# Graph aggregation: search in blocks of 4 edges, another plan of windows, additions moved to VectorE, more edges gathered

## The edit

Edge blocks of the search hold 4 edges instead of 16, and a window may start at every fourth edge. The plan of windows weighs a pass with other constants (85 + 86 per node of width, was 195 + 92). A search range no longer is the same for all 128 windows of a group: it starts `step` further on for every window. The first 410 chunks are counted, was 440, and 215 gathered, was 185. VectorE adds gathered rows to edge rows, not GpSimd. Early chunks are marked 32 nodes wide instead of 64. The buffers of edge rows for gathered chunks go from 10 to 8, those of gathered rows from 3 to 5, and the timetable has other constants.

```diff
-CROWS = 88
-FINE = 16
+CROWS = 82
+FINE = 4
@@ plan: runs() allows a mean that rarely exceeds P * t - (FINE - 1)
-            cost = sum(t * (195 + 92 * w) for t in ts) / nodes
+            cost = sum(t * (85 + 86 * w) for t in ts) / nodes
...
-        low, high = windows[g * P][0], windows[min(at, g * P + P) - 1][0]
-        a = math.floor((before(low) - 5.5 * spread(before(low))) / FINE) - 1
-        b = math.ceil((before(high) + 5.5 * spread(before(high))) / FINE) + 1
-        ranges.append((max(0, a), min(counted // FINE, b)))
+        starts = [before(b) for b, _, _ in windows[g * P:g * P + P]]
+        low = [math.floor((e - 5.5 * spread(e)) / FINE) - 1 for e in starts]
+        high = [math.ceil((e + 5.5 * spread(e)) / FINE) + 1 for e in starts]
+        best = None
+        for step in range(counted // FINE // P):
+            first = min(a - p * step for p, a in enumerate(low))
+            length = max(a - p * step for p, a in enumerate(high)) - first
+            if best is None or length < best.length:
+                best = Range(first, step, length)
+        ranges.append(best)
...
+def narrow_chunks(n_nodes, n_edges, chunk, wide, most):
...
+        node = math.ceil(n_nodes * ((at + 5.5 * math.sqrt(at * (1 - at / n_edges))) / n_edges) ** 2)
+        mean = before(node + wide) - before(node + 1)
+        tail = mean - chunk
+        if tail <= 0 or math.exp(-tail * tail / (2 * mean)) > RARE:
+            break
...
@@ timeline
-    cost = [x.n * (195 + 92 * x.width) + 500 for x in slots]
+    cost = [x.n * (85 + 86 * x.width) + 200 for x in slots]
-    FIRST, LAST = 90.0, 36.0 + 7.4 * gathered + 1.4 * groups
+    FIRST, LAST = 90.0, 36.0 + 6.7 * gathered + 1.4 * groups
-    jobs = [(36.0 + chunk * (k + 1.4) + 6.0, "gather", k) for k in range(gathered)]
+    jobs = [(36.0 + chunk * (k + 1) + 5.0, "gather", k) for k in range(gathered)]
@@ build
-    width_of = lambda kind, i: WIN
+    SLIM = WIN // 2
+    NARROW_ROWS = narrow_chunks(N, E, CHUNK, SLIM, CCH) // TILES
+    width_of = lambda kind, i: SLIM if kind == "count" and i < NARROW_ROWS * TILES else WIN
-    GSLOTS, XSLOTS, CSLOTS = 10, 3, 6
+    GSLOTS, XSLOTS, CSLOTS = 8, 5, 6
@@ GpSimd
-            def mix(k):
...
-                    if j == 1 and k:
-                        mix(k - 1)
...
-            mix(GCH - 1)
@@ VectorE
+                nc.vector.scalar_tensor_tensor(out=begins[g % 2][:, :], in0=row_at[:, :], scalar=float(x.step),
+                                               in1=run_t[:, g:g + 1], op0=ALU.mult, op1=ALU.add).then_inc(slanted, 1)
...
+            def mix(k):
+                s, t = k % GSLOTS, k % XSLOTS
+                dve.wait_ge(gin[s], 16 * (k // GSLOTS + 1))
+                dve.wait_ge(gathered[t], 16 * TILES * (k // XSLOTS + 1))
+                to = gmsg[:, s * TILES * D:(s + 1) * TILES * D]
+                nc.vector.tensor_tensor(to, to, xmsg[:, t * TILES * D:(t + 1) * TILES * D], ALU.add).then_inc(mixed, 1)
...
-                    onehot[place % OSLOTS][:, :].rearrange("p (j n) -> p j n", j=TILES),
-                    node_ps.unsqueeze(1).broadcast_to([P, TILES, WIN]),
-                    rel_t[:, c * TILES:(c + 1) * TILES].unsqueeze(2).broadcast_to([P, TILES, WIN]),
+                    onehot[place % OSLOTS][:, 0:TILES * w].rearrange("p (j n) -> p j n", j=TILES),
+                    node_ps[:, 0:w].unsqueeze(1).broadcast_to([P, TILES, w]),
+                    rel_t[:, c * TILES:(c + 1) * TILES].unsqueeze(2).broadcast_to([P, TILES, w]),
...
             for s in range(NS + 1):
                 for place, kind, i in JOBS_AT[s]:
                     mark(place, kind, i)
+                    if kind == "gather":
+                        mix(i)
```

More of the change, by code:

```diff
@@ L19 @@
 Piece = namedtuple("Piece", "unit at cols opens closes")
+Range = namedtuple("Range", "first step length")
 def rare_above(mean, cap):
@@ L86, in plan @@
     for g in range(groups):
-        low, high = windows[g * P][0], windows[min(at, g * P + P) - 1][0]
-        a = math.floor((before(low) - 5.5 * spread(before(low))) / FINE) - 1
-        b = math.ceil((before(high) + 5.5 * spread(before(high))) / FINE) + 1
-        ranges.append((max(0, a), min(counted // FINE, b)))
-    return units, slots, windows, ranges
+        starts = [before(b) for b, _, _ in windows[g * P:g * P + P]]
[8 more added lines that the diff above has]
+        ranges.append(best)
+    return units, slots, windows, ranges
+def narrow_chunks(n_nodes, n_edges, chunk, wide, most):
+    before = lambda n: n_edges * math.sqrt(min(n, n_nodes) / n_nodes)
+    count = 0
+    while count < most:
+        at = chunk * (count + 1)
+        node = math.ceil(n_nodes * ((at + 5.5 * math.sqrt(at * (1 - at / n_edges))) / n_edges) ** 2)
[3 more added lines that the diff above has]
+            break
+        count += 1
+    return count
 def within(value, top):
@@ L165, in build @@
     assert UNITS[-1].first + UNITS[-1].nodes <= N and BLOCKS >= 4 and GROUPS <= P
-    SPAN = max(b - a for a, b in RANGES)
+    SPAN = max(x.length for x in RANGES)
+    in_rows = lambda n: -(-max(1, n) // 16) * 16
+    FRONT = in_rows(-min(x.first for x in RANGES))
+    BACK = in_rows(max(x.first + (P - 1) * x.step + x.length for x in RANGES) - CFINE)
     REC = 3 * FINE
     RUN = P // FINE
-    PAD = max(0, max(RANGES[r // P][1] + RUN * j + RUN for r, (_, _, j) in enumerate(WINDOWS)) - CFINE)
-    assert PAD <= 5 * P
+    nth = [j for _, _, j in WINDOWS] + [WINDOWS[-1][2]] * (GROUPS * P - len(WINDOWS))
+    PAD = max(RANGES[r // P].first + r % P * RANGES[r // P].step + RANGES[r // P].length + RUN * (j + 1) for r, j in enumerate(nth))
+    PAD = -(-(PAD - CFINE) // P)
+    assert 0 < PAD <= RUN and max(FRONT, BACK) <= 160 * P
     DENSE = [u for u, x in enumerate(UNITS) if max(x.passes) * P > TOP]
@@ L219, in build @@
     out_v = out[0:(HI - 1) * P, :].rearrange("(h p) f -> p h f", p=P)
-    record_dram = nc.dram_tensor("edge_records", (CFINE + PAD, REC), i16, kind="Internal").ap()
-    most_dram = nc.dram_tensor("fine_most", (CFINE,), i16, kind="Internal").ap()
+    record_dram = nc.dram_tensor("edge_records", (CFINE + PAD * P, REC), i16, kind="Internal").ap()
+    most_dram = nc.dram_tensor("fine_most", (FRONT + CFINE + BACK,), i16, kind="Internal").ap()
     chunk_dram = nc.dram_tensor("chunk_rows", (2, NCH), i32, kind="Internal").ap()
@@ L242, in build @@
         degrees = sb("degrees", [P, BLOCKS])
-        over = sb("over", [P, len(DENSE)])
+        over = sb("over", [P, len(DENSE) + TILES])
         rel_t = sb("rel_t", [P, NCH * TILES], i16)
@@ L263, in build @@
         run_t = sb("run_t", [P, GROUPS])
+        row_at = sb("row_at", [P, 1])
+        begins = [sb(f"begins{k}", [P, 1]) for k in range(2)]
         sums = sb("sums", [P, XC])
@@ L289, in build @@
         record_out = counts[0][0:CROWS, 0:FINES * REC].bitcast(f32).rearrange("t (b k) -> t b k", k=REC // 2)
-        pad_out = onehot[0][:, 0:5 * REC // 2]
+        pad_out = onehot[0][:, 0:PAD * REC // 2]
+        front_out, back_out = (oh_lo[1 + k][0:16, 0:n // 16].bitcast(i16) for k, n in enumerate((FRONT, BACK)))
         node_list, run_list = (counts[1][0:1, k * LIST:(k + 1) * LIST].bitcast(i16) for k in range(2))
@@ L326, in build @@
                                                                sem("records_made"), sem("chunk_made"))
-        src_copied = sem("src_copied")
+        src_copied, wide_seen = sem("src_copied"), sem("wide_seen")
         turned = {n: sem(f"turned_{n}") for n in ("idx", "rel")}
@@ L331, in build @@
                                                                 sem("chunk_rows_in"))
+        ends_made, slanted = sem("ends_made"), sem("slanted")
         x_pad, x_ones = sem("x_pad"), sem("x_ones")
@@ L335, in build @@
         b2_parted, b2_rest = sem("b2_parted"), sem("b2_rest")
-        agg_zeroed, degrees_zeroed = sem("agg_zeroed"), sem("degrees_zeroed")
+        agg_zeroed, degrees_zeroed, over_zeroed = sem("agg_zeroed"), sem("degrees_zeroed"), sem("over_zeroed")
         most_in = [sem("most_in0"), sem("most_in1")]
@@ L418, in load_most @@
             def load_most(g):
-                a, b = RANGES[g]
+                x = RANGES[g]
                 if g >= 2:
                     sp.wait_ge(searched, g - 1)
-                sp.dma_start(most_b[g % 2][:, 0:b - a],
-                             most_dram[a:b].rearrange("(o n) -> o n", o=1).broadcast_to([P, b - a])).then_inc(most_in[g % 2], 16)
+                sp.dma_start(most_b[g % 2][:, 0:x.length],
+                             bass.AP(most_dram.tensor, FRONT + x.first, [[x.step, P], [1, x.length]])).then_inc(most_in[g % 2], 16)
             for k in range(4):
@@ L430, in _ @@
             sp.wait_ge(consts_made, 1)
-            sp.dma_start(record_dram[CFINE:CFINE + PAD, :].rearrange("(a b) k -> a (b k)", b=1),
-                         pad_out[0:PAD, 0:REC // 2].bitcast(i16)).then_inc(records_out, 16)
```

(36 more changed lines are left out.)

## What the kernel has to compute

```python
def _L0_gnn_ref(node_feat, edge_feat, src, dst, W1, b1, W2, b2):
    msg = node_feat[src] + edge_feat
    agg = jax.ops.segment_sum(msg, dst, num_segments=node_feat.shape[0])
    h = jax.nn.relu(agg @ W1 + b1)
    return h @ W2 + b2
x = _layernorm(x + _L0_gnn_ref(x, edge_attr_64, src, dst, W1, b1, W2, b2), axis=-1)
```

## Where the time went without the edit

| | |
|---|---|
| median of 3 runs | 1706.98 us |
| the profiled execution | 1705.19 us, span 1703.1 us |
| TensorE busy (matmul), whole span | 1472.2 us (86%) |
| VectorE busy, whole span | 1356.6 us (80%) |
| ScalarE busy, whole span | 901.4 us (53%) |
| GpSimd busy, whole span | 1136.8 us (67%) |
| 1000 to 1300 us: TensorE, VectorE, ScalarE, GpSimd | 288.0, 244.5, 188.0, 200.2 us |
| 1550 to 1703 us: the same | 137.5, 47.5, 46.7, 18.4 us |
| chain that ended last | TensorE 59%, VectorE 20%, issue 12% |

### Profiler output for the unedited kernel

One profiled execution on the slowest core, in us unless ns is written; L12 is line 12 of the kernel. 1 busy time (PEld: TensorE's weight loads), 2 busy tenths in 40 slices (PEclk: granted clock), 3 DMA queues, 4 the chain that ended last, 5 costly groups with the idle time before them and its releaser, 6 DMA issues.

```text
span 1703.1 us, 45021 instructions
## 1 busy us (share of the span) xinstructions
PE 1472.2 (86%) x16343; PEld 1241.7 (73%) x16344; DVE 1356.6 (80%) x3465; ACT 901.4 (53%) x1918; POOL 1136.8 (67%) x1226
## 2 busy tenths in 40 slices
PE   1156788989899898999999899999999989999997
PEld 1145567678888787777777788888889878888554
DVE  4469999999998888899899878887878877885233
ACT  1044456674565565544445466666566655664242
POOL 9688777877777778577677676676566666762011
PEclk8567999999999999999999999999999999999655
DMA  2833444434444333343333333333333333321122
GB/s 93 193 80 99 112 109 109 106 101 107 108 109 108 98 106 95 95 104 103 98 103 98 94 94 88 95 90 88 87 94 88 97 77 88 95 70 24 32 62 58
DMA packets 156588, 159.97 MB, mean 94 GB/s; under 512 B 52433, under 2 KB 140657, under 8 KB 156035
## 3 DMA queue, kind: packets, MB, share of 16 engines
q1 hardware_dynamic: 125045, 123.22, 25.2%
q0 software_dynamic: 31328, 33.91, 10.6%
HBM read 152.08 MB, written 4.93 MB: 92 GB/s over the span
## 4 chain that ended last, share of the span: by engine, by line
PE 59%; DVE 20%; issue 12%; ACT 3%; POOL 2%; DVEq 2%; DMA 1%; SPq 1%; POOLq 0%
PE sums_ps L1059 19%; PE counted_ps L1043 16%; PE chunk_ps L1027 15%; DVE oh_key L854 8%; DVE oh_lo L850 5%; DVE onehot L812 3%; PE counted_ps L1126 3%; PE chunk_ps L1140 3%; POOL counts L520 2%; ACT counts L662 2%; PE turn_ps L1071 2%; DVE lists L834 2%; DVE less_b L773 1%; DVEq L826 1%; PE chunk_ps L1136 1%
## 5 line engine op out<-in xcount | busy, mean ns | idle before, releaser
L550 POOL DMA_INDIRECT xmsg<-in_x,idx_t x925 | 889.1, 961 | 257.3 <-issue 238.2
L662 ACT CAST counts<-counted_ps 128x392 bf16<-128x392 f32 (+2 forms) x1513 | 732.0, 540 | 566.8 <-PE counted_ps L1043 549.8
L1043 PE MATMUL counted_ps<-oh_key,oh_lo 128*128 128x196 bf16 (+3 forms) x4482 | 546.4, 250 | 98.6 <-DVE oh_key L854 80.3
L854 DVE TENSOR_TENSOR oh_key<-counted_ps,tables 128x980 bf16<-128x980 f16 (+4 forms) x940 | 570.6, 607 | 0.0
L1059 PE MATMUL sums_ps<-x_parts,counts 128*128 128x193 bf16 (+4 forms) x4900 | 545.6, 250 | 0.1
L1059 PEld LDWEIGHTS sums_ps<-x_parts,counts 128*128 128x128 bf16 (+4 forms) x4900 | 440.1, 107 | 39.4 <-issue 2.6
L850 DVE TENSOR_TENSOR oh_lo<-counted_ps,tables 128x640 bf16<-128x640 f16 (+5 forms) x940 | 430.1, 458 | 27.3 <-PE counted_ps L1043 25.1
L1043 PEld LDWEIGHTS counted_ps<-oh_key,oh_lo 128*128 128x128 bf16 x4482 | 315.1, 99 | 182.8 <-DVE oh_key L854 115.0
L1027 PE MATMUL chunk_ps<-onehot,cmsg 128*64 128x64 f32 x4400 | 326.0, 227 | 12.6 <-DVE lists L834 11.8
L1027 PEld LDWEIGHTS chunk_ps<-onehot,cmsg 128*64 128x64 f32 x4400 | 287.2, 141 | 46.0 <-issue 38.5
L812 DVE TENSOR_TENSOR onehot<-counted_ps,rel_t 128x320 f32<-128x320 f32 x625 | 294.9, 472 | 0.2 <-issue 0.2
(11 more groups left out here) (94 smaller groups left out, 514.7 us busy)
## 6 DMA issues: line engine op xcount, KB each, us to landing
cmsg<-in_edge_attr SPq DMA_DIRECT2D x440, 160.0 KB
gmsg<-in_edge_attr SPq DMA_DIRECT2D x185, 160.0 KB
xmsg<-in_x,idx_t POOLq DMA_INDIRECT x925
x_parts<-in_x SPq DMA_DIRECT2D x12, 256.0 KB, 3.4
out_nodes<-x_parts SPq DMA_DIRECT2D x12, 256.0 KB, 2.6
edge_records<-counts SPq DMA_DIRECT2D x1, 1650.0 KB
lists<-in_src SPq DMA_DIRECT2D x1, 1562.5 KB
lists<-in_dst SPq DMA_DIRECT2D x1, 1562.5 KB
```

The source lines that it names most:

```text
L550: pool.indirect_dma_start(xmsg[:, at * D:(at + 1) * D], None, x, bass.IndirectOffsetOnAxis(ap=idx_t[:, of:of + 1], axis=0)).then_inc(gathe ...
L662: nc.scalar.copy(to, ps.rearrange("p (n h) -> p h n", h=HI)).then_inc(unit_kept, 1)
L854: nc.vector.tensor_tensor(oh_key[s % RING][:, 0:n * w].rearrange("p (k n o) -> p k n o", k=n, o=2), key_ps[:, 0:w].rearrange("p (n o) -> p ...
L1043: mm = nc.tensor.matmul(unit_ps[u % BANKS][:, col:col + slot.key_cols], oh_lo[s % RING][:, n * P:(n + 1) * P], oh_key[s % RING][:, n * slo ...
```

## Timing with the edit

Run time went down by 3.0%.

| | before | changed |
|---|---|---|
| median | 1706.98 us | 1654.31 us (3 runs, 1652.52 to 1654.74) |
| ratio to before, 95% interval | | 0.9695 [0.9679, 0.9711] |
| profiled span | 1703.1 us | 1652.9 us |
| busy TensorE, VectorE | 1472.2, 1356.6 us | 1358.2, 1220.2 us |
| busy ScalarE, GpSimd | 901.4, 1136.8 us | 780.1, 1123.4 us |

What follows compares the result with a forecast made beforehand. TensorE and VectorE, tied in order, bound the kernel before; GpSimd's gather issue would become the floor. 1,424 + 35 waits + 25 last chunk and sums + 117 last stage gave about 1,600; predicted 1,603 us, range 1,565 to 1,660.

Steps and rivals of the forecast that it cites:

- a floor by GpSimd: In the gathering stretch: GpSimd issuing gathers, one every 1.25 us, becomes the new limit at 1,424 us.
- the sum over GpSimd's time: Whole kernel: 1,424 us for GpSimd's gathers plus 35, 25 and 117 gives about 1,600 us.
- The loads: GpSimd's gather row: 215 gathered chunks at 6.23 us and 34 loads at 1.25 us, after 42 us.
- The waits: GpSimd's row: some waiting for VectorE's run_at stays, taken as 35 us, against 145 us before.
- The end: Last stage, from 1587 us to the end of the kernel before: stays at 117 us.
- The room left on the other engines: Stretch from 90 to 1560 us: TensorE about -230 us, VectorE about -160 net; alone they could end near 1,350.
- the counting matmuls: TensorE: counting matmuls become narrower and save 90 us.
- the multiplications: TensorE: six node blocks fewer save 60 us.
- the half-width chunk products: TensorE: chunk products of half the width save 80 us.
- VectorE's terms: VectorE: oh_key -155 of 571 us, oh_lo -45, marks -60 of 295, 215 additions about +100; net about -160.
- The strongest way to the other side: Additions on VectorE wait for each gather, TensorE behind: 1.1 us unhidden for each of 215, about 1,725 us; slower 0.04.

Runs made afterwards that it cites:

- run 13: Not a label, but part of "that last run 13% of all matmuls": the changed kernel with half of the multiplications left out on TensorE; 1645.11 us.

## Review

### Why the direction and the floor were right, and half of the gain was missing

**What set the time.** The measured gain of 52.7 us comes from a shift of work between engines: GpSimd gives up the addition of gathered rows, which VectorE takes, and issues the gathers of 30 more chunks (215 where it had 185), which TensorE and VectorE need not count any more. Both halves are needed. With the addition back on GpSimd the kernel took 1788.7 us; with the split put back to 185 gathered chunks and all the rest of the change kept it took 1705.4 us, no better than before (0.999 [0.9978, 1.0002]). The finer search brings nothing measurable here: with search blocks of 16 edges instead of 4 the kernel took 1653.3 us against 1654.3 us. The half-width marks, the plan's weights, the buffers and the timetable were not put back one by one, so whether the shift needs them is not shown.

**The forecast of a floor by GpSimd was right.** The prediction said that GpSimd's issue of gathers, 1.25 us each, would become the limit. It issues 1,110 indirect loads from 42 to 1504 us and waits only 57 us of that, 15 of them near the end for a result of VectorE. With every fifth gather left out the kernel fell to 1585.8 us; with 2,000 matmuls taken from TensorE it fell only to 1645.1 us. A load that GpSimd issues earlier or not at all shortens the kernel; work taken from TensorE hardly does.

**The step that failed is the sum over GpSimd's time.** The forecast was 1,603 us, the kernel took 1654.3 us. The sum read: 42 us until the first load, 1,382 us of loads, 35 of waits, 25 for the last chunk and sums, 117 for the last stage, about 1,600 us. Measured: 42 + 1,406 + 57 + 25.5 + 123 = 1653 us. Three terms were too small:

- The loads, by 24 us. The sum took 1.246 us for each, as in one clean stretch of the timeline; over the whole row they take 1.266 us (965 ns of busy time in the mean, where the clean stretch has 940 to 960). The mean on the page of before, 961 ns, was there to be used. The trace shows where the long loads stand: beside f32 additions and subtractions on VectorE. Two loads lasted 6.65 and 6.81 us, each beside two large subtractions; this is the first pair of lines:

```profile
136.06 6.75 DVE L908 TENSOR_TENSOR counts<-counts,x_parts 128x3136 f32<-128x3136 f32 x2
```

```profile
136.97 6.65 POOL L590 DMA_INDIRECT xmsg<-in_x,idx_t  x1 [0.30 <-issue]
```

  The kernel before has two such loads too (6.99 and 6.84 us). New are the short ones: 235 loads run beside one of the moved additions and take 986 ns in the mean, the others but for the two long ones 944 ns. That is 10 us in all. 50 loads last over 1.0 us; with the additions put back on GpSimd 4 do. So moving the addition to VectorE has a price on GpSimd's side that the prediction put at nothing. What in the chip ties the two engines together here, no run shows.
- The waits, by 22 us, and nearly all of that is a start 20 us later, which the prediction did not see. The table of edge records is stored in 82 rows instead of 88. The first search load stands behind that store, and the search started at 84.8 us instead of 65.3 us. With the table stored as 80 and 2 rows, the search started at 62.6 us, GpSimd's waits were 31 us and the kernel took 1634.8 us. From 72 to 79.2 us the DMA engines moved 0.39 MB, 20 rows of 19,200 bytes, with 12.5% of the time of 16 engines: the store ran on two of them, 0.72 us a row, and 41 rows in a row are 29.5 us. The Trainium skill has the rule for it, in DMA: Bandwidth & Descriptors, "Why a DMA increments its semaphore by 16 and not by 1": a transfer is dealt to the largest number of engines up to 16 that divides its outer size. By that rule 82 rows go to 2 engines, 88 to 11 and 80 to 16. For the 82 rows the trace agrees (the 12.5% above); for 88 and 80 no trace here counts the engines, and only the earlier start of the search fits.
- The end, by 6 us. They lie behind the last store in the chain of waits, as the kernel before and the changed kernel show it:

```profile
1696.19 2.60 DMA out_nodes<-x_parts
```

```profile
1639.75 2.60 DMA out_nodes<-x_parts
```

  From there it is 4.3 us to the end of the span before and 10.5 us after. With every fifth gather left out it is 5.9 us, so it varies among kernels with the same last stage. Its cause is open.

**The room left on the other engines was overrated, which the floor hid.** The prediction gave TensorE 230 us less work and an end of its stretch near 1,350 us. TensorE's busy time fell by 114 us, and with every fifth gather left out, so that GpSimd hardly was a limit, the stretch still ended at 1,461 us. By instruction groups, whose times overlap one another, the counting matmuls fell by 122 us (forecast -90) and the multiplications by 87 (-60, for six node blocks; it was seven). The term that failed is the half-width chunk products, forecast at -80 us: all chunk products together rose by 20 us. First the group of the kernel before, with 64 columns, then that of the changed kernel with 32, and two chunks in a row at 32 and at 64 columns in the changed kernel:

```profile
L1027 PE MATMUL chunk_ps<-onehot,cmsg 128*64 128x64 f32 x4400 | 326.0, 227 | 12.6 <-DVE lists L834 11.8
```

```profile
L1075 PE MATMUL chunk_ps<-onehot,cmsg 128*64 128x32 f32 x3800 | 289.2, 230 | 7.5 <-DVE lists L879 7.2 <-DVE onehot L857 0.2
```

```profile
1200.91 1.35 PE L1075 MATMUL chunk_ps<-onehot,cmsg 128*64 128x32 f32 x20
...
1456.50 1.38 PE L1075 MATMUL chunk_ps<-onehot,cmsg 128*64 128x64 f32 x20
```

Half the columns save 0.03 us of 1.38. The Trainium skill, TensorE: Matmul & The Clock Gate, "Back-to-back issue gap", puts all free sizes from 1 to 64 in one class of spacing, for a lone matmul at the full clock; the absence of a gain agrees with that, though these are f32 products, each with its own weight load. VectorE's terms held: oh_key -162 us (forecast -155), oh_lo -46 (-45), marks -61 (-60), additions +103 (+100). This overestimate did not cost accuracy only because GpSimd's floor stood above it: that the time came out inside the range is partly luck. At 185 gathered chunks, where the other engines are the limit, VectorE's busy time fell by 71 us, TensorE's by 21, ScalarE's rose by 19, and nothing was gained (1705.4 us).

**The strongest way to the other side did not come.** Additions in VectorE's order were feared to stop it at every chunk. VectorE waited 36 us for gathered rows in all, in 26 of 215 additions. GpSimd may run five chunks ahead; that this is the reason is likely, but no run had fewer buffers. The forecast's 1,725 us for this way cannot be added up from its terms: 215 times 1.1 us are 237 us, which on the 1,707 us of before would be 1,944 us. It also priced the addition on GpSimd at 1.0 us a chunk, where its own 7.0 us a chunk against 6.23 without makes it 0.77 us; its sum rests on the 6.23 and is not touched by this.

### What to carry to other kernels

When two groups of engines share divisible work, price one unit of it on each side and find where their ends meet; savings on the side that is not the limit stay invisible until work is moved to use them, and a price should be the mean over the whole row, with the waits at its start. Work moved from one engine to another can slow what the first still does: look at its instructions beside the moved ones. Check the row count of every large transfer ahead of the first dependent load: a constant that changes from 88 to 82 for another reason can leave a store on two DMA engines. Before halving a matmul's columns, see whether its time at the present size follows the columns at all.

### What the runs showed of the hardware

- An indirect load of 128 rows costs GpSimd about 0.94 us and another 0.30 us before the next one, if none of VectorE's f32 additions or subtractions runs beside it. Beside the moved additions (128 x 320, about 0.48 us each) 235 loads took 986 ns in the mean, and beside pairs of subtractions that take 6.75 us together two loads took 6.65 and 6.81 us.
- The store of 82 rows of 19,200 bytes kept two of 16 DMA engines busy (a share of 12.5% from 72 to 79.2 us) while TensorE, VectorE and ScalarE did nothing; with the same bytes in 80 and 2 rows the first search started 22 us earlier.
- TensorE's granted clock fell when its work came at GpSimd's pace: 0.74 in the mean from 113 to 400 us, between its levels of 1.2 and 2.4 GHz, where it had 0.92 before. With every fifth gather left out it was 0.82 there, with half of the multiplications left out 0.69. In that last run 13% of all matmuls were gone and TensorE's busy time fell from 1358.2 to 1270.0 us, by 6%: the counting matmuls that were left took 243 ns in the mean instead of 237.
